# A decoder layer on one core: the rounding offset is carried through TensorE's turns, each norm's last step stands on ScalarE, and both halves of a level are one VectorE product

## Chip, core and metric

The kernel runs on one core of one Trainium2 chip. The metric is the device time of one execution in microseconds (us); lower is better. The engines are TensorE (PE; PEld is its weight load), VectorE (DVE), ScalarE (ACT), GpSimd (POOL) and SyncE (SP, which here only issues DMAs). Each engine runs its own instructions in the order in which the program lists them and waits on semaphores that others raise.

## What is computed

x holds 8 batches of 256 tokens with 256 channels. Three sublayers follow each other, each with a residual and a layer norm:

```python
x = layernorm(x + attn(x))      # gated linear attention, 4 heads, quantised projections
x = layernorm(x + xattn(x, c))  # cross attention, 16 heads, 77 context tokens
x = layernorm(x + ffn(x))       # router, 2 of 8 experts, and a shared expert
# in attn, each of q, k, v, the gates and the output passes through
xn = x * rsqrt(mean(x*x) + 1e-8) * norm_w
s  = 127 / clip(max|xn|, 1e-5)
xq = clip(round(xn * s), -128, 127) / s          # then xq @ wq.T, wq rounded to -1, 0, 1
# scan over the tokens, for each head: S = exp(g_t) * S + k_t v_t ; o_t = q_t S
```

## The kernel before

Tokens stand on the partitions, two tiles of 128 for a batch. The program has two parts. In the first, eight batches pass through attention (`quantise`, `turn`, `project`, `gates`, `levels`, `outputs`), then `cross` and `router`; batches overlap, and a table `PLAN` gives each step of each engine a due time, from which `weave` makes one list for each engine. The table sets only the order; the engines run as fast as their waits let them. In the second part the experts run: `shared` (8 jobs), `tiles` (39 tiles of 128 tokens) and `final`.

`quantise`: GpSimd multiplies x by five norm weights (L694), ScalarE scales by s and adds 12582912.0 (`ROUND`), which rounds to whole numbers (L1233), and VectorE subtracts `ROUND` again into bf16 `xi` (L1571). `turn` transposes `xi` on TensorE, two projections to a PSUM bank (L839), and ScalarE copies the banks to `xT` (L1242). The output projection does the same with `yw`, `yi` (L1702, L1705 on VectorE, L950 on TensorE).

`levels` replaces the scan by products that grow in width h = 1, 2, ... 64. At each level TensorE forms a block of scores (`s`n, L911 and L916); then VectorE multiplies one half of the columns of Q by gates (`m`n, L1638) while GpSimd multiplies the other half of k (`k`n, L707), and the next level's scores wait for both. VectorE also makes the gates of the next level (`t`n, L1641).

Each layer norm ends with one Newton step for the inverse root in four small VectorE operations (L1471 to L1477) and the norm's application to x on VectorE (L1666, two tiles).

Between the last `outputs` and the experts stands a tail. SyncE waits for the last batch's attention and its norm's ScalarE step (`rs2`), then loads 27 expert weight matrices into the space that attention has used (L657). ScalarE rounds each to bf16 (`hi`, L1392), seven low halves are made on VectorE (`lo`, L1766) and twenty on GpSimd (L737); `hi` of matrix q waits for `lo` of matrix q-2. `warm` matmuls (L782) have no result that is used: they stand at planned places in TensorE's list. `shared` starts behind all that `PLAN` holds (L1063 turns x, L1079 is the first product).

## Time and profile before

| | |
|---|---|
| median of three runs | 869.18 us (867.1 to 869.79) |
| the profiled execution | 866.45 us, of which the span from first to last instruction is 864.6 |
| TensorE, VectorE, ScalarE, GpSimd busy | 673.5, 537.5, 394.1, 274.3 us |
| mean granted TensorE clock | 0.885 of full speed |
| chain that ended last | TensorE 53%, VectorE 25%, ScalarE 9%, DMA 4%, GpSimd 3% of the span |

A busy share is an average over stages with different limits. The granted clock has two levels, 1.00 (2.4 GHz) and 0.50 (1.2 GHz); a number between them is a mean over a stretch. Matmul ends are modelled, so a busy TensorE need not be at its peak.

### The profile page before, as it was taken

Reading aid. Unit: us, or ns where it says so; the run is one execution under the profiler, and the core shown is the slowest. Engines: PE = TensorE matmul, PEld = TensorE weight load, DVE = VectorE, ACT = ScalarE, POOL = GpSimd, SP = SyncE. Lnnn points to the kernel's source line nnn. Section 1 sums busy time; section 2 is a strip of 40 time slices with the busy share of each in tenths; the row PEclk is TensorE's granted clock in tenths of the full one; section 3 lists DMA queues with packets and bytes.
Section 4 is the critical chain, followed back from the end, with each engine's and each line's share of the span. In section 5 each row is a group of like instructions: output and inputs, shape, how many; then the busy total and the mean of one; then the engine's idle time right before and its main releaser. Section 6 shows DMA issues by size and latency. Waiting matters only on the chain.

```text
span 864.6 us, 19981 instructions
## 1 busy us (share of the span) xinstructions
PE 673.5 (78%) x7919; PEld 445.5 (52%) x7919; DVE 537.5 (62%) x1441; ACT 394.1 (46%) x844; POOL 274.3 (32%) x260
## 2 busy tenths in 40 slices
PE   0159688789899999989795787679999999999500
PEld 0026355556575656565542434468856666666300
DVE  2977898887889998665566422665533333333277
ACT  1447956755775766543246422223333444444200
POOL 4315244051422412121108820017512222222374
PEclk9989896878999999986899667799999999999855
DMA  7082000000000000000069100002301111211144
GB/s 246 0 294 67 1 3 2 2 2 2 3 2 3 2 4 2 3 3 2 1 229 374 55 0 6 1 11 99 111 19 62 62 56 56 61 52 62 50 135 137
DMA packets 39878, 49.30 MB, mean 57 GB/s; under 512 B 5649, under 2 KB 31983, under 8 KB 39788
## 3 DMA queue, kind: packets, MB, share of 16 engines
q1 hardware_dynamic: 34796, 37.51, 13.0%
q0 software_dynamic: 3072, 8.39, 3.1%
q10 hardware_dynamic: 1920, 2.13, 0.7%
q8 instruction: 65, 1.06, 0.5%
q14 instruction: 25, 0.20, 0.1%
HBM read 31.51 MB, written 16.52 MB: 56 GB/s over the span
## 4 chain that ended last, share of the span: by engine, by line
PE 53%; DVE 25%; ACT 9%; DMA 4%; issue 4%; POOL 3%; SPq 1%; ACTq 0%; POOLq 0%; DVEq 0%
PE psum L1133 11%; PE psum L1155 6%; PE psum L1010 4%; PE psum L1079 3%; PE psum L782 3%; PE psum L1093 3%; POOL early L763 2%; PE psum L911 2%; PE psum L989 2%; PE psum L1143 2%; PE psum L1013 2%; PE psum L941 2%; DVE st L1547 2%; PE psum L976 1%; DVE late L1728 1%
## 5 line engine op out<-in xcount | busy, mean ns | idle before, releaser
L1133 PE MATMUL psum<-early,late 128*128 x468 | 107.4, 379 | 1.3 <-issue 1.2
L707 POOL TENSOR_TENSOR early<-early 128x256 f32<-128x256 f32 x56 | 42.8, 763 | 180.3 <-PE psum L911 147.7
L753 POOL TENSOR_TENSOR late<-late 128x512 bf16<-128x512 f32 x39 | 42.5, 1090 | 145.6 <-ACT late L1441 145.6
L694 POOL TENSOR_TENSOR early<-x,early 128x512 f32<-128x512 f32 x40 | 52.6, 1326 | 66.4 <-DVE early L1571 59.3
L1133 PEld LDWEIGHTS psum<-early,late 128*128 128x128 bf16 x468 | 45.8, 98 | 48.5 <-issue 2.3
L1912 DVE TENSOR_TENSOR late<-late,psum 128x512 f32<-128x512 f32 x39 | 26.9, 691 | 70.4 <-PE psum L1133 67.3
L782 PE MATMUL psum<-late,ident_bf 125*128 125x512 bf16 x229 | 68.3, 418 | 0.0
L746 POOL DMA_INDIRECT x_slots<-x,slot x32 | 31.6, 989 | 86.5 <-DVE late L1858 77.0
L1155 PE MATMUL psum<-early,late 128*128 x468 | 57.3, 273 | 0.0
L737 POOL TENSOR_TENSOR early<-early 128x1024 bf16<-128x1024 f32 x20 | 41.9, 2122 | 29.9 <-ACT early L1392 29.8
L1441 ACT ACTIVATE late<-late 128x512 bf16<-128x512 f32 x39 | 24.6, 631 | 57.6 <-DVE late L1912 57.6
L1362 ACT ACTIVATE late<-psum 77x512 f32<-77x512 f32 x64 | 34.4, 588 | 35.6 <-PE psum L1013 35.6
L1079 PE MATMUL psum<-late,early 128*128 128x256 bf16 x384 | 47.2, 279 | 2.7 <-DVE late L1887 2.7
L1010 PE MATMUL psum<-late 32*77 32x256 f32 x256 | 47.4, 455 | 1.3 <-ACT late L1362 0.8
L1155 PEld LDWEIGHTS psum<-early,late 128*128 128x128 bf16 x468 | 44.2, 98 | 4.4
L1233 ACT ACTIVATE early<-early,round_c,st 128x256 f32<-128x256 f32 x80 | 41.4, 589 | 9.4 <-DVE st L1563 7.1
L1079 PEld LDWEIGHTS psum<-late,early 128*128 128x128 bf16 x384 | 38.0, 100 | 9.6 <-DVE late L1887 3.7
L1905 DVE TENSOR_TENSOR late<-psum,late 128x256 bf16<-128x256 f32 x39 | 16.5, 424 | 41.4 <-ACT late L1430 41.4
L911 PE MATMUL psum<-early 64*32 64x32 f32 x3072 | 36.9, 203 | 6.1 <-DVE early L1650 5.8
L911 PEld LDWEIGHTS psum<-early 64*32 64x32 f32 x3072 | 31.5, 109 | 19.4 <-DVE early L1650 10.2
L1638 DVE TENSOR_TENSOR early<-early 128x256 f32<-128x256 f32 x56 | 31.1, 555 | 15.3 <-PE psum L911 9.8
L1437 ACT ACTIVATE late<-psum 128x512 f32<-128x512 f32 x39 | 23.3, 597 | 34.4 <-PE psum L1133 34.4
...
## 6 DMA issues: line engine op xcount, KB each, us to landing
...
```

The source lines that it names most:

```text
L694: e.tensor_tensor(xn[:, j].rearrange("p (i d) -> p i d", i=NT), x[:, b * NT:(b + 1) * NT, :], bcast(norm_w[:, j], NT), ALU.mult).then_inc( ...
L707: e.tensor_tensor(Kv[:, :, :, 0], Kv[:, :, :, 0], F_[:, :, :, 1:2].to_broadcast([P, DC, nb, h]), ALU.mult).then_inc(*lev_g.of(b, f"k{n}"))
L737: e.tensor_tensor(split_of(q, LO), raw_w[q], split_of(q, HI), ALU.subtract).then_inc(*w_g.of(0, f"lo{q}"))
L753: e.tensor_tensor(tl_r[k % 2], h_r[k % 2], th_r[k % 2], ALU.subtract).then_inc(*th_g.of(k, "lo"))
L782: e.matmul(banks[2], ident_bf[0:KH, :], pick[0:KH].rearrange("p n k -> p (n k)")[:, 0:512], start=True, stop=True)
L911: mm = e.matmul(heads[s0:s0 + 32, hd, to:to + 32], k[r0:r0 + DK, c, at:at + 32], queries[r0:r0 + DK, c, at:at + 32], start=True, stop=True)
L1010: e.matmul(banks[6 + k][0:S2, u * L:(u + 1) * L], xkz[32 * g:32 * g + 32, c, b, u, :], xq[32 * g:32 * g + 32, c, :], start=u == 0, stop=False)
L1079: mm = e.matmul(bank[:, 0:CH], w_part(0, k, part, d * F + f * P, P), xx[:, d, :], start=pi == 0 and d == 0, stop=pi == 2 and d == DC - 1)
L1133: mm = e.matmul(bank[:], xx[:, d, :], w_part(expert + 1, half, part, d * F, F), start=pi == 0 and d == 0, stop=pi == 2 and d == DC - 1)
L1155: mm = e.matmul(bank[:, 0:D], hT[:, q, f, :], w_part(expert + 1, 2, part, f * D, D), start=pi == 0 and f == 0, stop=pi == 2 and f == FC - 1)
L1233: e.activation(a, a, ACT.Identity, bias=round_c[:, 0:1], scale=st[:, 20 + 2 * j + i:21 + 2 * j + i]).then_inc(*quant_a.of(b, f"rd{j}{i}"))
L1362: e.activation(pT[:, c, g], banks[6 + g % 2][0:S2, :].rearrange("p (e t) -> p e t", e=2), ACT.Exp).then_inc(*x_a.of(b, f"e{2 * m + u}"))
```

## The change

ScalarE still rounds by adding `ROUND`, but nothing is subtracted before the turn. TensorE transposes the f32 numbers with the offset in them (one projection to a bank, five turns in place of three), and ScalarE subtracts `ROUND` while it copies the bank to bf16. In `outputs` the scaling and rounding move from VectorE to ScalarE as well. A layer norm's Newton step is three operations in place of four; VectorE adds one that makes -mean/std, and ScalarE applies the norm as scale and bias. Q and k of a batch stand in one buffer, so that one VectorE product of twice the width covers what L1638 and L707 did; GpSimd has no level work left. Some chains of small VectorE operations are merged. `PLAN` is new throughout, with 324 `warm` matmuls where there were 229.

```diff
-PLAN_END = 534.6
+PLAN_END = 510.7
...
-        k_r = ring("attention", 2, [P, DC, L])
+        qk_r = ring("attention", 2, [P, 2, DC, L])
+        Q_r, k_r = ([qk[:, n] for qk in qk_r] for n in range(2))
...
-        def halves(buf, h):
-            return buf.rearrange("p c (n two w) -> p c n two w", two=2, w=h)
-
-        def factors(b, h):
+        def level_pair(b, h):
+
             nb = L // (2 * h)
-            at_h = L - 2 * L // h
-            T = gate_r[b % 2] if h == 1 else tot[:, :, at_h:at_h + 2 * nb]
-            return nb, T.rearrange("p c (n two) -> p c n two", two=2)
+            qk = qk_r[b % 2]
+            data = bass.AP(qk.tensor, qk.offset + h, [list(qk.ap[0]), [DC * L - h, 2], [2 * h, DC * nb], [1, h]])
+            T = level_gates(b, h)
+            return data, T.rearrange("p (n two) -> p two n", two=2).unsqueeze(3).to_broadcast([P, 2, DC * nb, h])
+
+        def level_gates(b, h):
+            if h == 1:
+                return gate_r[b % 2].rearrange("p c l -> p (c l)")
+            return tot[:, DC * (L - 2 * L // h):DC * (L - L // h)]
...
-            def levels(b):
-                k = k_r[b % 2]
-                for n, h in enumerate(LEVELS, 1):
-                    yield
-                    nb, F_ = factors(b, h)
-                    Kv = halves(k, h)
-                    w.wait_ge(*lev_p.at(b, f"s{n}"))
-                    w.wait_ge(*(gate_a.at(b, "gate") if h == 1 else lev_v.at(b, f"t{n - 1}")))
-                    if n > 1:
-                        w.wait_ge(*lev_g.at(b, f"k{n - 1}"))
-                    e.tensor_tensor(Kv[:, :, :, 0], Kv[:, :, :, 0], F_[:, :, :, 1:2].to_broadcast([P, DC, nb, h]), ALU.mult).then_inc(*lev_g.of(b, f"k{n}"))
...
             def turn(b):
-                for g in range(3):
-                    yield
-                    js = range(2 * g, min(2 * g + 2, NORMS))
-                    bank = banks[4 + g % 2]
-                    tb = bank[:].bitcast(BF16)
-                    w.wait_ge(*prep_a.at(0, "ident"))
-                    w.wait_ge(*quant_v.at(b, f"xi{js[-1]}"))
-                    if g == 0:
+                for j in range(NORMS):
+                    yield
+                    bank = banks[4 + j % 2]
+                    w.wait_ge(ld_const, 48)
+                    w.wait_ge(*quant_a.at(b, f"rd{j}1"))
+                    if j == 0:
                         w.wait_ge(*(proj_a.at(b - 1, "zT") if b else prep_v.at(0, "mean")))
-                    if g == 1:
+                    elif j == 1:
                         w.wait_ge(*gate_v.at(b - 1, "lg"))
-                    if g == 2:
-                        w.wait_ge(*turn_a.at(b, "t0"))
-                    for j in js:
-                        for c in range(DC):
-                            for i in range(NT):
-                                o = (j % 2) * DC * L + c * L + i * P
-                                mm = e.transpose(tb[:, o:o + P], xi[:, j, i * D + c * P:i * D + (c + 1) * P], ident_bf[:])
-                    mm.then_inc(*turn_p.of(b, f"t{g}"))
+                    else:
+                        w.wait_ge(*turn_a.at(b, f"t{j - 2}"))
+                    for c in range(DC):
+                        for i in range(NT):
+                            mm = e.transpose(bank[:, c * L + i * P:c * L + (i + 1) * P], xn[:, j, i * D + c * P:i * D + (c + 1) * P], ident[:])
+                    mm.then_inc(*turn_p.of(b, f"t{j}"))
...
-                    w.wait_ge(*out_v.at(b, f"i{i}"))
-                    tb = banks[2 + i][:].bitcast(BF16)
+                    w.wait_ge(*out_a.at(b, f"w{i}"))
                     for c in range(VC):
-                        mm = e.transpose(tb[:, c * P:(c + 1) * P], yi_r[i][:, c * P:(c + 1) * P], ident_bf[:])
+                        mm = e.transpose(banks[2 + i][:, c * P:(c + 1) * P], yw_r[i][:, c * P:(c + 1) * P], ident[:])
                     mm.then_inc(*out_p.of(b, f"t{i}"))
...
             def turn(b):
-                for g in range(3):
-                    yield
-                    k = 2 if g < 2 else 1
-                    tb = banks[4 + g % 2][:].bitcast(BF16)
-                    w.wait_ge(*turn_p.at(b, f"t{g}"))
-                    w.wait_ge(*proj_p.at(b - 1, ("k", "v1", "g1")[g]))
-                    e.activation(xT[:, 2 * g:2 * g + k], tb[:, 0:k * DC * L].rearrange("p (j c l) -> p j c l", j=k, c=DC), ACT.Copy).then_inc(*turn_a.of(b, f"t{g}"))
+                for j in range(NORMS):
+                    yield
+                    w.wait_ge(*turn_p.at(b, f"t{j}"))
+                    w.wait_ge(*proj_p.at(b - 1, ("q", "k", "v1", "z", "g1")[j]))
+                    w.wait_ge(*prep_v.at(0, "unround"))
+                    e.activation(xT[:, j], banks[4 + j % 2][:].rearrange("p (c l) -> p c l", c=DC), ACT.Identity, bias=unround_c[:, 0:1]).then_inc(*turn_a.of(b, f"t{j}"))
...
                 for i in range(NT):
                     yield
+                    w.wait_ge(*out_v.at(b, "s2"))
+                    w.wait_ge(*prep_v.at(0, "round"))
+                    e.activation(yw_r[i], yw_r[i], ACT.Identity, bias=round_c[:, 0:1], scale=st3[:, 8 + i:9 + i]).then_inc(*out_a.of(b, f"w{i}"))
+                for i in range(NT):
+                    yield
                     w.wait_ge(*out_p.at(b, f"t{i}"))
                     w.wait_ge(*out_p.at(b - 1, f"o{i}"))
...
-                    e.activation(yT_r[i], banks[2 + i][:].bitcast(BF16)[:, 0:VC * P].rearrange("p (c t) -> p c t", c=VC), ACT.Copy).then_inc(*out_a.of(b, f"t{i}"))
+                    e.activation(yT_r[i], banks[2 + i][:].rearrange("p (c t) -> p c t", c=VC), ACT.Identity, bias=unround_c[:, 0:1]).then_inc(*out_a.of(b, f"t{i}"))
...
+                yield
+                w.wait_ge(*out_v.at(b, "nm"))
+                for i in range(NT):
+                    xi = x[:, b * NT + i, :]
+                    e.activation(xi, xi, ACT.Identity, bias=st3[:, 12 + i:13 + i], scale=st3[:, 14 + i:15 + i]).then_inc(*out_a.of(b, f"x{i}"))
...
                 e.tensor_tensor(tmp, r, r, ALU.mult).then_inc(*st.of(item, names[0]))
                 w.wait_ge(*st.at(item, names[0]))
-                e.tensor_tensor(tmp, tmp, v, ALU.mult).then_inc(*st.of(item, names[1]))
+                e.scalar_tensor_tensor(tmp, tmp, -0.5, v, ALU.mult, ALU.mult).then_inc(*st.of(item, names[1]))
                 w.wait_ge(*st.at(item, names[1]))
-                e.tensor_scalar(tmp, tmp, -0.5, 1.5, ALU.mult, ALU.add).then_inc(*st.of(item, names[2]))
+                e.scalar_tensor_tensor(r, tmp, 1.5, r, ALU.add, ALU.mult).then_inc(*st.of(item, names[2]))
                 w.wait_ge(*st.at(item, names[2]))
-                e.tensor_tensor(r, r, tmp, ALU.mult).then_inc(*st.of(item, names[3]))
-                w.wait_ge(*st.at(item, names[3]))
 
...
-                for j in range(NORMS):
-                    yield
-                    w.wait_ge(*quant_a.at(b, f"rd{j}1"))
-                    w.wait_ge(*turn_p.at(b - 1, f"t{j // 2}"))
-                    e.tensor_scalar(xi[:, j, :], xn[:, j, :], ROUND, None, ALU.subtract).then_inc(*quant_v.of(b, f"xi{j}"))
...
-                Q = Q_r[b % 2]
                 for n, h in enumerate([0] + LEVELS):
                     if h:
                         yield
-                        nb, F_ = factors(b, h)
-                        Qv = halves(Q, h)
+                        pair, gates_ = level_pair(b, h)
                         w.wait_ge(*lev_p.at(b, f"s{n}"))
                         if h > 1:
                             w.wait_ge(*lev_v.at(b, f"t{n - 1}"))
-                        e.tensor_tensor(Qv[:, :, :, 1], Qv[:, :, :, 1], F_[:, :, :, 0:1].to_broadcast([P, DC, nb, h]), ALU.mult).then_inc(*lev_v.of(b, f"m{n}"))
+                        e.tensor_tensor(pair, pair, gates_, ALU.mult).then_inc(*lev_v.of(b, f"m{n}"))
                         if h < 64:
-                            w.wait_ge(*lev_g.at(b - 1, f"k{n + 1}"))
-                            e.tensor_tensor(tot[:, :, L - 2 * nb:L - nb], F_[:, :, :, 0], F_[:, :, :, 1], ALU.mult).then_inc(*lev_v.of(b, f"t{n}"))
+                            T_ = level_gates(b, h).rearrange("p (n two) -> p n two", two=2)
+                            e.tensor_tensor(level_gates(b, 2 * h), T_[:, :, 0], T_[:, :, 1], ALU.mult).then_inc(*lev_v.of(b, f"t{n}"))
...
-                newton(steps_, b, mv[:, :, 1], st[3], st[2], ("m1", "m2", "m3", "m4"))
-                for i in range(NT):
-                    e.tensor_scalar(x[:, b * NT + i, :], x[:, b * NT + i, :], mv[:, i, 0:1], st[3][:, i:i + 1], ALU.subtract, ALU.mult).then_inc(*steps_.of(b, f"x{i}"))
+                newton(steps_, b, mv[:, :, 1], st[3], st[2], ("m1", "m2", "m3"))
+                e.scalar_tensor_tensor(st[2], mv[:, :, 0], -1.0, st[3], ALU.mult, ALU.mult).then_inc(*steps_.of(b, "nm"))
...
-                e.tensor_tensor(st3[:, 8:10], st3[:, 8:10], st3[:, 4:6], ALU.mult).then_inc(*out_v.of(b, "s1"))
-                w.wait_ge(*out_v.at(b, "s1"))
-                e.tensor_scalar(st3[:, 8:10], st3[:, 8:10], 127.0, None, ALU.mult).then_inc(*out_v.of(b, "s2"))
-                for i in range(NT):
-                    e.tensor_scalar(st3[:, 10 + i:11 + i], st3[:, 6 + i:7 + i], w_unit[:, 5:6], None, ALU.mult).then_inc(*out_v.of(b, f"u{i}"))
-                w.wait_ge(*out_v.at(b, "u1"))
-                for i in range(NT):
-                    yield
-                    e.tensor_scalar(yw_r[i], yw_r[i], st3[:, 8 + i:9 + i], ROUND, ALU.mult, ALU.add).then_inc(*out_v.of(b, f"w{i}"))
-                    w.wait_ge(*out_v.at(b, f"w{i}"))
-                    w.wait_ge(*out_p.at(b - 1, f"t{i}"))
-                    e.tensor_scalar(yi_r[i], yw_r[i], ROUND, None, ALU.subtract).then_inc(*out_v.of(b, f"i{i}"))
+                e.scalar_tensor_tensor(st3[:, 8:10], st3[:, 8:10], 127.0, st3[:, 4:6], ALU.mult, ALU.mult).then_inc(*out_v.of(b, "s2"))
+                e.tensor_scalar(st3[:, 10:12], st3[:, 6:8], w_unit[:, 5:6], None, ALU.mult).then_inc(*out_v.of(b, "u"))
```

Three places in the engines' lists show what the new table moves. First TensorE where the last batch's output projection stands (L950 and L956 before, L932 and L938 in the change). Before, it stands between the scores of batch 6's cross attention (L985, L989):

```order
L950 MATMUL psum<-ident_bf,early 128x128 x8
L985 MATMUL psum<-late,ident_bf 128x308 x2
L989 MATMUL psum<-late 128x154 x4
L956 MATMUL psum<-early 128x256 x8
L985 MATMUL psum<-late,ident_bf 128x308 x2
L989 MATMUL psum<-late 128x154 x4
L782 MATMUL psum<-late,ident_bf 128x512 x7
L985 MATMUL psum<-late,ident_bf 128x308 x2
L989 MATMUL psum<-late 128x154 x4
```

In the change:

```order
L1003 MATMUL psum<-late 32x256 x16
L1008 MATMUL psum<-late 32x256 x16
L1014 MATMUL psum<-late 128x256 x4
L932 MATMUL psum<-ident,early 128x128 x8
L938 MATMUL psum<-early 128x256 x8
L771 MATMUL psum<-late,ident_bf 128x512 x7
L1022 MATMUL psum<-ident,x 128x128 x4
```

The rest of batch 6's cross attention (L1003, L1008, L1014) now stands ahead of it, so behind it only batch 7's cross attention is left.

Second, TensorE between the last batch's cross attention (L1032 before, L1014 in the change: its output projection), the router (L1040 and L1047, or L1022 and L1029) and the first product of the shared expert (L1079, or L1061). Before:

```order
L1032 MATMUL psum<-late 128x256 x4
L782 MATMUL psum<-late,ident_bf 128x512
L1040 MATMUL psum<-ident,x 128x128 x4
L782 MATMUL psum<-late,ident_bf 128x512 x2
L1047 MATMUL psum<-gateT,x2T 128x8 x4
L782 MATMUL psum<-late,ident_bf 128x512
L1063 MATMUL psum<-ident,x 128x128 x8
L1079 MATMUL psum<-late,early 128x256 x48
```

In the change:

```order
L1014 MATMUL psum<-late 128x256 x4
L771 MATMUL psum<-late,ident_bf 128x512 x47
L1022 MATMUL psum<-ident,x 128x128 x4
L771 MATMUL psum<-late,ident_bf 128x512 x5
L1029 MATMUL psum<-gateT,x2T 128x8 x4
L771 MATMUL psum<-late,ident_bf 128x512 x70
L1045 MATMUL psum<-ident,x 128x128 x8
L1061 MATMUL psum<-late,early 128x256 x48
```

Where 1 + 2 + 1 `warm` matmuls (L782) stood, 47 + 5 + 70 (L771) stand.

Third, ScalarE in the tail. L1392, or L1388, is `hi`; L1372 and L1374, or L1363 and L1365, are a norm's logarithm and exponential; L1380 and L1384, or L1376 and L1380, belong to the router. Before (batch 6):

```order
L1392 ACTIVATE early<-early 128x1024 x3
L1372 ACTIVATE stx<-stx 128x2
L1374 ACTIVATE stx<-stx 128x2
L1392 ACTIVATE early<-early 128x1024 x5
L1380 ACTIVATE x2T<-psum 128x512
L1392 ACTIVATE early<-early 128x1024 x2
L1348 ACTIVATE late<-psum 128x512
L1384 ACTIVATE lg<-lg 128x16
```

In the change (batch 7), L1370 applies the norm:

```order
L1388 ACTIVATE early<-early 128x1024 x3
L1363 ACTIVATE stx<-stx 128x2
L1365 ACTIVATE stx<-stx 128x2
L1388 ACTIVATE early<-early 128x1024 x3
L1370 ACTIVATE x<-x,stx 128x256 x2
L1388 ACTIVATE early<-early 128x1024
L1376 ACTIVATE x2T<-psum 128x512
L1388 ACTIVATE early<-early 128x1024
L1380 ACTIVATE lg<-lg 128x16
L1388 ACTIVATE early<-early 128x1024 x6
```

The norm of batch 7 now stands among the weights, where that of batch 6 stood, and its application waits in ScalarE's list behind nineteen of the 27 `hi`.

## Rows read from the trace of the kernel before

**Rows 1.** Two stretches: us, busy of PE, PEld, DVE, ACT, POOL; clock; DMA.

```profile
62.00:439.00 377.00, 330.82 (x5440) 220.15 (x5438) 302.66 (x922) 228.44 (x508) 107.53 (x109) 0.89 0.03 9
543.00:865.00 322.00, 253.89 (x1931) 179.03 (x1928) 152.74 (x355) 103.17 (x236) 104.46 (x103) 0.90 0.21 65
```

**Rows 2.** Groups by line and shape: VectorE operations that go or move.

```profile
L1571 DVE TENSOR_SCALAR early<-early 128x512 bf16<-128x512 f32 x40 | 23.7, 614 | 3.0 <-ACT early L1233 3.0
...
L1702 DVE TENSOR_SCALAR early<-early,st 128x512 f32<-128x512 f32 x16 | 8.6, 536 | 0.2
...
L1705 DVE TENSOR_SCALAR early<-early 128x512 bf16<-128x512 f32 x16 | 6.8, 427 | 0.5
...
L1666 DVE TENSOR_SCALAR x<-x,st 128x256 f32<-128x256 f32 x16 | 6.3, 436 | 0.3
...
L1475 DVE TENSOR_SCALAR st<-st 128x2 f32<-128x2 f32 x32 | 7.7, 240 | 1.1
```

**Rows 3.** Groups by line and shape: products of a level, a plain full-width product.

```profile
L707 POOL TENSOR_TENSOR early<-early 128x256 f32<-128x256 f32 x56 | 42.8, 763 | 180.3 <-PE psum L911 147.7 <-PE psum L916 32.6
...
L1638 DVE TENSOR_TENSOR early<-early 128x256 f32<-128x256 f32 x56 | 31.1, 555 | 15.3 <-PE psum L911 9.8 <-PE psum L916 5.2
...
L1626 DVE TENSOR_TENSOR early<-early 128x512 f32<-128x512 f32 x8 | 6.8, 855 | 0.7 <-ACT early L1294 0.5
```

**Rows 4.** Groups by line and shape: copies from PSUM and scaling on ScalarE.

```profile
L1242 ACT ACTIVATE early<-psum 128x1024 bf16<-128x1024 bf16 x16 | 16.0, 1018 | 11.0 <-PE psum L839 11.0
...
L1265 ACT ACTIVATE early<-psum,st 128x512 f32<-128x512 f32 x16 | 10.6, 683 | 0.9 <-PE psum L866 0.9
...
L1233 ACT ACTIVATE early<-early,round_c,st 128x256 f32<-128x256 f32 x80 | 41.4, 589 | 9.4 <-DVE st L1563 7.1 <-DVE st L1561 2.0
```

**Rows 5.** One stretch, `warm` matmuls alone: us, busy of PE and PEld, clock.

```profile
62.00:439.00 377.00, 38.86 (x137) 12.18 (x137) 0.89 0.03 9
```

**Rows 6.** TensorE in order of time: start, us, what, wait before.

```profile
230.52 0.61 PE L839 MATMUL psum<-ident_bf,early 128*128 128x128 bf16 x8
...
427.60 1.09 PE L970 MATMUL psum<-ident,x 128*128 128x128 f32 x4 [1.03 <-DVE st L1688]
...
462.57 2.00 PE L1032 MATMUL psum<-late 128*128 128x256 f32 x8 [1.97 <-DVE late L1744]
...
464.41 3.40 PE L782 MATMUL psum<-late,ident_bf 125*128 125x512 bf16 x15
480.58 1.11 PE L1040 MATMUL psum<-ident,x 128*128 128x128 f32 x4 [12.77 <-DVE x L1666]
...
538.79 1.06 PE L1063 MATMUL psum<-ident,x 128*128 128x128 f32 x4
...
542.82 2.55 PE L1079 MATMUL psum<-late,early 128*128 128x256 bf16 x11
...
550.16 0.60 PE L1063 MATMUL psum<-ident,x 128*128 128x128 f32 x4
```

**Rows 7.** VectorE in order of time, in the tail.

```profile
446.83 1.23 DVE L1766 TENSOR_TENSOR early<-early 128x1024 bf16<-128x1024 f32 x1 [2.48 <-ACT early L1392]
...
464.61 0.69 DVE L1749 TENSOR_TENSOR x<-psum,x 128x512 f32<-128x512 f32 x1 [2.09 <-PE psum L1032]
...
469.98 2.04 DVE L1473 TENSOR_TENSOR stx<-stx 128x2 f32<-128x2 f32 x1
...
476.22 4.30 DVE L1666 TENSOR_SCALAR x<-x,stx 128x256 f32<-128x256 f32 x2
```

**Rows 8.** SyncE's queue in order of time: the first of 27 weight loads.

```profile
439.05 0.37 SPq L657 DMA_DIRECT2D early<-in_sw1T  x1
```

**Rows 9.** GpSimd in order of time: low halves of the weights, first and last.

```profile
457.36 23.02 POOL L737 TENSOR_TENSOR early<-early 128x1024 bf16<-128x1024 f32 x11 [26.87 <-ACT early L1392]
...
501.22 2.12 POOL L737 TENSOR_TENSOR early<-early 128x1024 bf16<-128x1024 f32 x1
```

**Rows 10.** One stretch of eight us after TensorE had sat still.

```profile
480.50:488.50 8.00, 7.80 (x26) 5.36 (x27) 0.37 (x3) 4.98 (x7) 5.04 (x3) 0.50 0.00 0
```

355 lines of the change are left out of this document (168 added, 187 removed), and 188 rows, old and new, of the table PLAN.

## The prediction

> **What bounds the kernel now.** I read the stretches first, to see which engine is full in which part. From 62 to 439 us eight batches pass; TensorE is busy 331 of 377 us, VectorE 303 (80%), ScalarE 228 (61%), GpSimd 108 [rows 1]. TensorE's share misleads: 137 `warm` matmuls are 39 us of it [rows 5], so its own work is 292 us, 77%. Neither engine is full: the stage is a weave of chains, and the chain that ended last in the whole span is one half TensorE, one quarter VectorE (table of the profile). From 543 us the experts run, TensorE 254 of 322 us at a clock of 0.90 [rows 1]; the change leaves them as they are.
>
> Then I read the three engines in order of time between 427 and 543 us, the tail. Batch 6's cross attention begins at 427.60 and its output projection ends at 464.57 [rows 6], 37.0 us. The weight loads start at 439.05 [rows 8]. GpSimd's low halves run from 457.36 to 503.34 [rows 9]. Batch 6's norm starts at 464.61, one of its 128x2 operations takes 2.04 us, and its application, two tiles, 4.30 us, to 480.52 [rows 7]; TensorE had waited 12.77 us for it and then turns at half pace [rows 6]. Only now does batch 7's cross attention begin, and the first product of the experts comes at 542.82 [rows 6]. So two cross attentions with their norms stand one behind the other after the loads begin: 542.8 - 439.0 = 103.8 us. This is the stage in which I expect the change to decide.
>
> **The tail in the change.** The order rows put all of batch 6's cross attention ahead of the last output projection, so the loads, call their start t0, begin with only batch 7's left. I walk its chain from t0:
> - The norm of `outputs` must still be applied, on ScalarE now: two operations like L1233 (128x256, two pointers, 589 ns [rows 4]) and a small VectorE one of 0.2 us like L1475 [rows 2], with the hand-overs some 2.3 us.
> - Cross attention as batch 6's, 37.0 us [rows 6]. The output projection that stood in its middle is gone (eight turns and eight products, an estimate of 2 us from eight turns in 0.61 us at full clock [rows 6]); three low halves now stand between its maxima on VectorE, 1.23 us each with the wait for their `hi` [rows 7], 3 to 4 us. Together 38, so t0 + 40.
> - The norm, beside GpSimd's low halves as batch 6's was: 464.61 to 476.22 is 11.6 us [rows 7], and then 1.2 us on ScalarE in place of 4.30: t0 + 53. The application stands behind nineteen `hi`, the last of which waits for seventeen low halves, ten of them GpSimd's. Those start 18 us behind t0 now [rows 8, 9], and by my estimate six later in the change, since the norm's application (2.3) and batch 7's first copies stand ahead; ten at 2.1 us (11 in 23.02 [rows 9]) and 3 us of stalls then end near t0 + 48. It is close.
> - Router: four f32 turns 1.1 us [rows 6], a copy like L1265 0.68 [rows 4], a narrow f32 product of about two turns' length, maximum, subtraction and exponential at some 0.2 us like L1475 [rows 2], and five hand-overs; an estimate of 5 us: t0 + 58.
> - Seventy `warm` matmuls where one stood. They run at 3.40/15 = 0.227 us each at full clock [rows 6], 15.9 us; at half clock twice that, 31.7. After TensorE had sat still for 12.77 us, the eight us behind it ran at 0.50, that is 1.2 GHz [rows 10]. In the change it sits still for less, because 47 `warm` matmuls stand in that wait. I take the first 8 us at half clock, and the other 52 at full: 20 us, t0 + 78.
> - Turn, high and low part of x: 3.3 us (538.79 to 542.82 is 4.0 at half clock [rows 6]): t0 + 81.3.
>
> The weights end just ahead of that. GpSimd's twenty low halves take 46 us with their gaps (457.36 to 503.34 [rows 9]), so they end near t0 + 71, and ScalarE's last `hi` with them. With t0 unchanged the first product falls at 439.0 + 81.3 = 520.3, 22.5 us earlier. It would also find TensorE at full clock: four f32 turns take 1.06 us at 538.79 and 0.60 at 550.16 [rows 6], so some 3 us of work at half pace gain 1.5 us. Together -24.
>
> **What shifts t0.** Per stage of eight batches:
> - VectorE loses L1571 (23.7), L1702 and L1705 (8.6 + 6.8) and 32 applications of a norm (16 are L1666 with `st`, 436 ns; 32 make 14.0) [rows 2]: 53 us. The wide product is the price that no row shows. Below, it is L1638's own 555 ns (nothing added, if the second half runs in the shadow of a fixed cost); above, L1626 with 855 ns, a product of that width [rows 3]. I take 690, nearer to the middle since much of L1638's mean comes from GpSimd's work beside it, which goes: 56 x 0.135 = 7.6 us. Bounds 0 to 17. Newton's operation less and the operation for -mean/std cancel at 240 ns each [rows 2]. Net -45 us, of which about 40 in this stage: 80% busy becomes 70%.
> - GpSimd loses L707, 42.8 us [rows 3], of which nothing hangs once VectorE makes both halves.
> - ScalarE gains per batch: copies 5 x 0.683 (L1265, a pointer and 128x512 from PSUM) against 2 x 1.018 + 0.59, +0.8; two roundings of `outputs`, +1.2; four applications, +2.4 [rows 4]. 4.4 x 8 = 35 us, 61% becomes 70%.
> - TensorE turns f32 in place of bf16, 28 a batch: 0.60/4 against 0.61/8 us at full clock [rows 6], 224 x 0.074 = 17 us. At half clock, 1.09/4 against twice 0.076, 27 us. It also takes the second half of batch 6's cross attention into this stage, at most half of its 37 us, 18. So its own work goes from 292 to 327 or 337 of 377 us, 87 to 89%.
>
> The two pull against each other. If VectorE's relief counted at its share of the chain, a third of 45 us, t0 would come 15 us earlier. If TensorE binds in half of the stage, its 35 to 45 us more count by half, 20 us later. Between them lies 39 us of `warm` matmuls, which stand in TensorE's waits and which the order has about as often as before; real work that falls into such a wait costs nothing as long as the `warm` matmul is what fills the rest. I take 0, ends -15 and +20.
>
> A page rule speaks against the moves to ScalarE. The Trainium skill (Perfetto Trace Analysis, Optimizing Scalar/DVE Operations) has it that VectorE is faster where one of its performance modes is to be had, and that work should go to ScalarE where VectorE is saturated. The trace agrees with the first half: 0.589 us against 0.436 for one application [rows 2, 4]. With 80% against 61% [rows 1] it half agrees on the second; if all 32 applications lay on the path, the move would cost 32 x 0.153 = 4.9 us, and the sum would be 847.
>
> For GpSimd's neighbours the Trainium skill (SBUF — State Buffer, Who interferes with whom) says that a VectorE instruction with two SBUF inputs waits for a whole GpSimd instruction that reads SBUF, and ScalarE never does. The trace agrees (2.04 us for a 128x2 beside low halves of 2.1 us [rows 7, 9]); the new Newton steps have two such inputs and keep the wait, and the application on ScalarE escapes it. No term above needs this.
>
> **Sum.** 866.45 - 24 + 0 = 842.5 us, against the profiled execution; the median of the runs lies 2.7 above that, so I say 842 to 843: 842.5.
>
> **Rivals.**
> - Relief wins: t0 comes 15 us earlier, or half of that and the seventy `warm` all run at full clock (-4 in the tail): 823 to 831. For it speaks VectorE's 80%; against it that TensorE gains what VectorE loses. 18%.
> - TensorE binds half-way, t0 + 15: 857. For it speak 87 to 89% of own work, against it the 39 us of `warm`. 16%.
> - The tail is slow: all seventy `warm` at half clock (+12), or GpSimd's low halves hold the nineteenth `hi` and with it the norm (as long as TensorE idles there): 853 to 855. For it [rows 10]; against it the 47 `warm` in the wait. 9%.
> - The other side: TensorE binds throughout the stage and the `warm` matmuls, which can't be skipped, add to its work. Its 35 to 45 us more then count whole, less some 10 of waits filled: t0 + 30, 872. It decides from t0 + 27 on. A wide product of 1.2 us would work the same way on VectorE (56 x 0.65 = 36 us), but both rows of [rows 3] are below that. 11%.
> - The change does nothing: tail and stage cancel, t0 + 22 to 27: 5%.
>
> **How the numbers follow.** The forecast, 834 to 851, has 41%. The range 822 to 862 adds both middle rivals and the slow tail, and leaves out the last two and some of the relief beyond 15 us. A measurement of this kernel can tell about 0.3%, 2.6 us, from no change. Faster takes the forecast and the first three rivals, 84%; within 0.3% 5%; slower 11%.
>
> **What the profile after would show.** The first weight load near 439 (424 to 459 for the two ends), the first product of the experts about 81 us behind it; 70 `warm` matmuls in about 20 us with a clock that rises within them; L1621 at 0.56 to 0.86 us; VectorE near 70% and TensorE above 90% with its `warm` from 62 us to the loads. The forecast is wrong if the first load moves by more than 15 us, if TensorE's waits in the stage are all behind ScalarE's copies (L1223), or if the `hi` behind which the norm is applied come later than the norm.

## The result, and the profile after

The changed kernel takes 820.2 us (817.4 to 824.4), the kernel before 868.1 on the same chip (866.7 to 869.8): a ratio of 0.945 (0.940 to 0.950). The forecast was 842.5, with a range from 822 to 862. The direction was right; the gain is 48 us where 26 were forecast, and the time lies below the range.

The profiled execution took 822.25 us (span 820.4). I cut both spans at the two marks that the forecast uses, the first weight load and the first product of the experts:

| | before | forecast | after |
|---|---|---|---|
| first weight load (t0) | 439.05 | 439 (424 to 459) | 433.67 |
| from there to the experts' first product | 103.8 | 81.3 | 67.5 |
| from there to the end of the span | 321.8 | 320.3 | 319.3 |

So 36.3 of the 44.2 us of span came in the tail, 5.4 in the attention part, 2.5 in the experts. Two stretches of the changed kernel, which answer to [rows 1], with the columns named:

```profile
core 0: us, PE busy (x) PEld busy (x) DVE busy (x) ACT busy (x) POOL busy (x), PEclk, DMA share, GB/s
62.00:434.00 372.00, 343.12 (x5590) 226.10 (x5588) 259.85 (x774) 261.27 (x571) 65.56 (x53) 0.96 0.02 7
500.00:820.00 320.00, 251.41 (x1934) 178.42 (x1934) 152.18 (x352) 103.11 (x236) 105.31 (x103) 0.91 0.21 66
```

VectorE is busy 260 of 372 us and ScalarE 261, 70% each, both as forecast. TensorE is busy 343 us, at a clock of 0.96 where it was 0.89. Of that, the `warm` matmuls (L771, which answers to [rows 5]):

```profile
62.00:434.00 372.00, 42.73 (x152) 13.67 (x152) 0.96 0.02 7
```

TensorE's own work is thus 300 us. The forecast said 327 to 337. The groups by line, the wide product first (against [rows 3]), then the f32 turns, ScalarE's copies and the norm's application (the figure behind the busy time is the mean from start to end of one operation, in ns; matmuls overlap, so for TensorE the busy time is the one to add up):

```profile
L1621 DVE TENSOR_TENSOR early<-early 128x512 f32<-128x512 f32 x56 | 41.8, 746 | 16.4 <-PE psum L895 13.6 <-PE psum L900 2.2
...
L824 PE MATMUL psum<-ident,early 128*128 128x128 f32 x160 | 27.9, 314 | 11.1 <-DVE late L1504 6.5 <-ACT early L1215 1.8 <-DVE early L1608 1.6
...
L1223 ACT ACTIVATE early<-psum,unround_c 128x512 bf16<-128x512 f32 x40 | 26.0, 681 | 12.7 <-PE psum L824 12.5
...
L1370 ACT ACTIVATE x<-x,stx 128x256 f32<-128x256 f32 x16 | 8.7, 592 | 6.7 <-DVE stx L1648 6.7
```

The tail begins with the load on SyncE's queue (against [rows 8]):

```profile
433.67 0.37 SPq L658 DMA_DIRECT2D early<-in_sw1T  x1
```

TensorE in order of time behind it, against [rows 6]:

```profile
435.99 0.63 PE L952 MATMUL psum<-ident,x 128*128 128x128 f32 x4
...
466.68 2.00 PE L1014 MATMUL psum<-late 128*128 128x256 f32 x8
...
468.51 10.31 PE L771 MATMUL psum<-late,ident_bf 125*128 125x512 bf16 x47
...
481.14 0.66 PE L1022 MATMUL psum<-ident,x 128*128 128x128 f32 x4 [2.32 <-ACT x L1370]
...
483.53 15.27 PE L771 MATMUL psum<-late,ident_bf 125*128 125x512 bf16 x70
...
498.64 0.60 PE L1045 MATMUL psum<-ident,x 128*128 128x128 f32 x4
...
501.14 5.44 PE L1061 MATMUL psum<-late,early 128*128 128x256 bf16 x48
```

Batch 7's cross attention begins 2.3 us behind the load and its output projection (L1014) ends at 468.68: 32.7 us. The 47 `warm` fill the norm's time but for 2.3 us. The 70 take 15.1 us, 0.216 each, at full clock throughout:

```profile
483.50:498.60 15.10, 15.10 (x72) 6.93 (x72) 0.35 (x2) 7.83 (x8) 15.10 (x8) 1.00 0.01 2
```

VectorE in the same norm (against [rows 7]), then ScalarE:

```profile
468.71 0.69 DVE L1722 TENSOR_TENSOR x<-psum,x 128x512 f32<-128x512 f32 x1 [2.09 <-PE psum L1014]
...
477.92 2.04 DVE L1648 SCALAR_TENSOR_TENSOR stx<-stx 128x2 f32<-128x2 f32 x1
```

```profile
480.00 1.09 ACT L1370 ACTIVATE x<-x,stx 128x256 f32<-128x256 f32 x2 [3.07 <-DVE stx L1648]
...
494.72 1.06 ACT L1388 ACTIVATE early<-early 128x1024 bf16<-128x1024 f32 x1 [1.03 <-POOL early L726]
...
495.80 1.28 ACT L1392 ACT_TABLE_LOAD   x1
```

The operation for -mean/std takes 2.04 us beside GpSimd's low halves and the application follows it at once; ScalarE had waited 3.07 us for it, so the nineteen `hi` ahead were not what held it. The last `hi` ends at 495.8 and ScalarE's table load behind it at 497.1, 1.6 us ahead of the first turn of x for the experts: the weights' chain and TensorE's chain end nearly together.

### The profile page after: what moved, and what is told of

Read it like the earlier page. It is cut to its first block, busy times and chain, and to the rows that moved or that the text cites. A ratio compares the mean times of both kernels' runs of the same rounds, so it can differ in the third digit from the quotient of the medians.

```text
span 820.4 us, 19920 instructions
## 1 busy us (share of the span) xinstructions
PE 675.2 (82%) x8014; PEld 446.7 (54%) x8014; DVE 476.7 (58%) x1262; ACT 429.0 (52%) x908; POOL 233.4 (28%) x204
## 4 chain that ended last, share of the span: by engine, by line
PE 59%; DVE 19%; ACT 11%; DMA 4%; issue 3%; POOL 2%; SPq 1%; ACTq 0%; DVEq 0%; POOLq 0%
PE psum L1115 12%; PE psum L1137 6%; PE psum L771 4%; PE psum L992 4%; PE psum L1075 3%; PE psum L1061 2%; PE psum L971 2%; PE psum L895 2%; PE psum L1125 2%; POOL early L752 2%; PE psum L1014 2%; DVE late L1701 2%; PE psum L958 2%; PE psum L995 2%; PE psum L924 1%
## 5 line engine op out<-in xcount | busy, mean ns | idle before, releaser
L771 PE MATMUL psum<-late,ident_bf 125*128 125x512 bf16 x324 | 82.8, 385 | 1.5 <-DVE x L1683 1.5
L704 POOL TENSOR_TENSOR early<-early 128x512 f32<-128x512 f32 x16 | 18.6, 1162 | 162.1 <-DVE early L1658 162.1
L1621 DVE TENSOR_TENSOR early<-early 128x512 f32<-128x512 f32 x56 | 41.8, 746 | 16.4 <-PE psum L895 13.6
L1061 PE MATMUL psum<-late,early 128*128 128x256 bf16 x384 | 45.1, 272 | 3.1 <-DVE late L1860 3.1
L771 PEld LDWEIGHTS psum<-late,ident_bf 125*128 125x128 bf16 x324 | 30.0, 99 | 31.8 <-issue 3.3
L1137 PEld LDWEIGHTS psum<-early,late 128*128 128x128 bf16 x468 | 44.2, 98 | 4.5
L992 PE MATMUL psum<-late 32*77 32x256 f32 x256 | 42.3, 405 | 3.9 <-ACT late L1353 2.7
L1061 PEld LDWEIGHTS psum<-late,early 128*128 128x128 bf16 x384 | 36.8, 97 | 9.1 <-DVE late L1860 4.2
```

The costliest lines, as they stand in the source:

```text
L771: e.matmul(banks[2], ident_bf[0:KH, :], pick[0:KH].rearrange("p n k -> p (n k)")[:, 0:512], start=True, stop=True)
L992: e.matmul(banks[6 + k][0:S2, u * L:(u + 1) * L], xkz[32 * g:32 * g + 32, c, b, u, :], xq[32 * g:32 * g + 32, c, :], start=u == 0, stop=False)
L1061: mm = e.matmul(bank[:, 0:CH], w_part(0, k, part, d * F + f * P, P), xx[:, d, :], start=pi == 0 and d == 0, stop=pi == 2 and d == DC - 1)
L1137: mm = e.matmul(bank[:, 0:D], hT[:, q, f, :], w_part(expert + 1, 2, part, f * D, D), start=pi == 0 and f == 0, stop=pi == 2 and f == FC - 1)
L1621: e.tensor_tensor(pair, pair, gates_, ALU.mult).then_inc(*lev_v.of(b, f"m{n}"))
```

## The experiments

Each ran beside the kernel before on one chip. "Ratio" is to that kernel, with its 95% interval; t0 and the experts' first product come from the one profiled execution. Kernels whose attention part is the same (the changed kernel, and those without `warm` in the tail or in the last cross attention) had t0 at 433.7, 430.6 and 429.3, so 4 us there cannot be read from one profile. Differences in us between kernels are worked out from the ratios, a hundredth being 8.7 us; their intervals leave some 5 us open. "To the product" is the time from t0 to the experts' first product.

| kernel | ratio | t0 | to the product |
|---|---|---|---|
| the change | 0.945 (0.940 to 0.950) | 433.7 | 67.5 |
| o_crosslate | 1.005 (1.001 to 1.009) | 432.6 | 120.1 |
| o_late_no70 | 0.989 (0.984 to 0.994) | 427.2 | 107.1 |
| u_all | 0.976 (0.971 to 0.982) | 458.4 | 70.1 |
| u_bf16 | 0.975 (0.969 to 0.981) | 454.4 | 67.5 |
| u_poolk | 0.958 (0.951 to 0.966) | 439.1 | 69.1 |
| u_dvenorm | 0.962 (0.956 to 0.968) | 441.6 | 70.1 |
| u_twohalf | 0.951 (0.944 to 0.957) | 434.2 | 67.5 |
| s_busy | 0.956 (0.950 to 0.963) | 440.0 | 67.5 |
| s_turn2 | 0.961 (0.952 to 0.969) | 445.4 | 67.5 |
| s_nowarm | 0.995 (0.990 to 0.999) | 482.9 | 67.5 |
| t_notail | 0.947 (0.942 to 0.952) | 430.6 | 65.9 |
| t_nocross7 | 0.961 (0.953 to 0.968) | 429.3 | 79.0 |
| b_warm | 0.994 (0.990 to 0.998) | 438.5 | 94.8 |
| b_norm | 1.014 (1.007 to 1.021) | 447.6 | 101.6 |
| b_wide | 1.011 (1.007 to 1.014) | 456.1 | 104.0 |

My theory, once the result was known, was that the order and TensorE's clock made the gain and that I had priced parts of the tail at half clock; its rival was that VectorE's relief made it.

**o_crosslate.** Batch 6's cross attention back behind the loads, by its due times and all that follows it:

```diff
+PLAN_END += 42
+for _e in PLAN:
+    for _s in ("cross", "router"):
+        if _s in PLAN[_e]:
+            for _b in (6, 7):
+                PLAN[_e][_s][_b] = [at + 42 for at in PLAN[_e][_s][_b]]
...
```

> The changed kernel with batch 6's cross attention put back where it stood before: its scores behind the last output projection's turns, batch 7's cross attention and the experts behind it, with the same 27 extra warm matmuls in its gaps as before. All operations stay as in the change. Theory 'order': a whole cross attention with its norm (33 to 40 us) lies behind the weight loads again, and the loads start at most 5 us earlier because the attention part is rid of it; 820 + 30 to 36 = 850 to 856 us. Rival 'relief' (the cheaper operations make the time, the place of the cross attention follows): at most 10 us slower, 820 to 830.

The whole gain was gone. But part of that is an artefact, seen on TensorE:

```profile
535.08 15.27 PE L780 MATMUL psum<-late,ident_bf 125*128 125x512 bf16 x70
...
552.69 5.44 PE L1070 MATMUL psum<-late,early 128*128 128x256 bf16 x48
```

The seventy stand in the way here: ScalarE's last `hi` had ended at 505.1, 30 us before they began. **o_late_no70** takes them out:

```diff
+PLAN["tensor"]["warm"] = [at for at in PLAN["tensor"]["warm"] if at < 494]
```

> The kernel with batch 6's cross attention put back behind the weight loads, now also without the 70 warm matmuls behind the router, which there only stood in the way (the weights were ready at 507, the seventy began at 535). What is left is the price of the order alone. Theory 'order': the first product comes at 538 to 541 in place of 552.7, with the router's turns and the first products partly at half clock; 858 to 864, so the place of one cross attention is worth 38 to 44 us with all cheaper operations kept. Rival 'the seventy made it': below 845.

```profile
427.22 0.37 SPq L669 DMA_DIRECT2D early<-in_sw1T  x1
...
534.30 7.55 PE L1072 MATMUL psum<-late,early 128*128 128x256 bf16 x48
```

It came as "order" had it: 0.989 against 0.945, some 38 us for the place of one cross attention, with every cheaper operation kept. From the load to the product it is 107.1 us, no shorter than the 103.8 before: the whole gain of the tail hangs on that place. t0 is at 427.2 and 432.6 in these two, where the kernels that take the whole of batch 6's cross attention ahead of the loads have it at 429.3 to 433.7. The means lie 1 us apart, less than one profile can tell, so the second half of it cost the attention part little or nothing, where I had charged up to 18.

**u_all, u_bf16, u_poolk, u_dvenorm.** The operations undone in the new order, together and one by one. The core of each:

```diff
-mm = e.transpose(bank[...], xn[...], ident[:])
+e.tensor_scalar(xi[:, j, :], xn[:, j, :], ROUND, None, ALU.subtract)   # VectorE
+mm = e.transpose(tb[...], xi[...], ident_bf[:])
...
-e.tensor_tensor(pair, pair, gates_, ALU.mult)
+e.tensor_tensor(pair[:, 0], pair[:, 0], gates_[:, 0], ALU.mult)   # VectorE
+e.tensor_tensor(pair[:, 1], pair[:, 1], gates_[:, 1], ALU.mult)   # GpSimd
...
-e.activation(xi, xi, ACT.Identity, bias=..., scale=...)
+e.tensor_scalar(x[...], x[...], mv[:, i, 0:1], st[3][:, i:i + 1], ALU.subtract, ALU.mult)
```

> The changed kernel's order, with three of its operations undone at once: VectorE subtracts the offset again and TensorE turns bf16; GpSimd makes the product of k and VectorE only that of Q; VectorE applies the norms. The quantisation of the outputs stays on ScalarE and Newton has three steps. Theory 'order': the new order is worth most of the 48 us by itself, and VectorE at 75 to 80 per cent in the attention part costs 5 to 15 of it; 825 to 835. Rival 'relief': without the relief batch 6's cross attention comes late and the attention part is longer by a good part of VectorE's 45 us; 850 to 865.

> The changed kernel with the carried offset alone undone for the five projections: VectorE subtracts it into bf16 behind ScalarE's rounding (40 operations of 0.6 us, a hop more between ScalarE and TensorE), TensorE turns bf16, ScalarE copies without a bias. The outputs keep the carried offset. All three undone at once put the loads 24.8 us later (458.4 against 433.7). Theory 'hop' (what the relief gives is a shorter chain ahead of TensorE): this part carries half of it or more, loads 12 to 20 us later, 832 to 842. Rival 'busy' (the 24.8 us spread by VectorE's busy time, 24 of 45 us, less the 17 that the f32 turns cost TensorE): 3 to 8 us, 823 to 828.

> The changed kernel with GpSimd's product of k back beside VectorE's product of Q (both 128x256); all else as in the change. Theory 'relief by hops': the two halves ran side by side and the slower of them (0.76 us on GpSimd) is about the wide product's 0.746 us, so little changes; 818 to 824. Rival 'neighbour': GpSimd's work beside VectorE's slows both (L1638 took 0.555 with up to 1.36 us) and stands in front of GpSimd's norm products; 8 us or more slower, 828 to 835.

> The changed kernel with the norms applied by VectorE again, right behind Newton's steps; three Newton steps stay. Theory 'hop': one hop less (VectorE to ScalarE) and 0.44 in place of 0.59 us each, so the attention part is not slower by more than 2 us; in the tail the application beside GpSimd's low halves takes 4.3 in place of 1.1 us, with TensorE at full clock a loss of about 2 to 3 us that the weights' chain hides; 819 to 824. Rival 'busy': 14 us more for VectorE bring a third of them, 824 to 828.

All four are slower than the change beyond their intervals, and each has its effect at t0. My "order" theory gave the operations 5 to 15 us; u_all says 27, and its 850.9 us lie at the near end of the rival's 850 to 865. The theory fell on that point: order and operations are both needed. At t0 the two pull against each other: u_all has it 19 us later than the kernel before (458.4 against 439.05), and the operations take 25 of that back. The offset carried through the turns is the largest part, 26 us, a little beyond what "hop" had. GpSimd's product costs 12, as "neighbour" had it, and VectorE's norm 14, more than either theory. One by one they add up to 52, together to 27, so none of the three figures is a price by itself. And all four kernels keep an order that was made for the new operations; what an order made for the old ones would give was not run. In u_bf16's attention part (from 62 us to t0):

```profile
62.00:454.00 392.00, 349.59 (x5587) 225.75 (x5586) 276.95 (x806) 258.42 (x571) 65.82 (x52) 0.92 0.02 8
```

VectorE is at 71%, far from full, and TensorE, whose turns are now the shorter ones, is busy longer than in the change (350 against 343 us), at 0.92.

**s_busy, s_turn2.** What in u_bf16 is VectorE's time, and what could f32 turns cost TensorE?

```diff
+e.tensor_scalar(xi[:, j, :], xn[:, j, :], ROUND, None, ALU.subtract)   # xi has no reader
...
-for c in range(DC):
+for c in list(range(DC)) * 2:
```

> The changed kernel with VectorE's 40 subtractions of the offset back in their places, into a buffer that nobody reads; TensorE still turns the f32 numbers and waits for ScalarE alone. So VectorE's work is there again and the hop is not. With both, the loads came 20.8 us later (454.4 against 433.7) and the time was 23 us longer, though TensorE's turns were the shorter bf16 ones. Theory 'hop' (TensorE waits for one engine more at each turn): loads within 6 us of the change, 820 to 828. Rival 'queue' (24 us more in VectorE's list delay what stands behind them): loads 12 us or more later, 833 to 845.

> The changed kernel with each of the five projections' turns done twice into the same bank: 160 f32 turns more on TensorE (20 a batch), nothing else. At 0.15 us each that is 24 us at full clock, 48 at half; it prices what the f32 turns in place of bf16 can have cost. Theory 'TensorE has slack' (the turns fall into waits that warm matmuls fill today): loads less than 8 us later, 820 to 829. Rival 'TensorE binds' (its own work is 88 per cent of the attention part): all of it counts, loads 20 to 28 us later, 840 to 850.

s_busy lies between the two theories, at the edge of "hop": t0 at 440.0 is 6 to 11 us later than in the three kernels above, against 21 to 25 for u_bf16. So VectorE's queue can account for at most half of u_bf16's loss (in both runs GpSimd's next norm products wait for the subtraction too). I put the rest down to TensorE's wait for one engine more, but that is by elimination, and the traces do not bear it out at the turns themselves. TensorE's turns from 62 us to t0, first in u_bf16, then in the change:

```profile
L828 PE MATMUL psum<-ident_bf,early 128*128 128x128 bf16 x140 | 14.3, 239 | 5.0 <-DVE early L1619 3.6 <-ACT early L1227 1.2 <-DVE early L1570 0.2
...
L824 PE MATMUL psum<-ident,early 128*128 128x128 f32 x140 | 22.6, 298 | 2.4 <-DVE early L1608 1.6 <-ACT early L1223 0.8
```

Behind the subtraction (L1570) they sat still for 0.2 us. How the rest of the loss comes about stays open. s_turn2's group of turns, twice the number in the change:

```profile
L824 PE MATMUL psum<-ident,early 128*128 128x128 f32 x320 | 45.0, 294 | 9.5 <-DVE late L1504 6.5 <-ACT early L1215 1.8 <-DVE early L1608 1.1
```

17.1 us more of TensorE than the 27.9 above put t0 later by 12 to 16 and the time up by 13. Between its two theories again: TensorE's time does count in this order, for two thirds or more.

**u_twohalf.** The wide product as two on VectorE, so width alone:

> The changed kernel with the one wide product of a level as two on VectorE, 128x256 each, right behind each other; GpSimd stays out. It prices the width: 0.746 us for the wide one against two at 0.41 to 0.43 that start one after the other. Theory 'neighbour' (GpSimd's part was what cost 10 us when it was put back): 0.1 us more in each of 56 levels at most, loads 0 to 4 us later, 820 to 825. Rival 'VectorE per operation': the second operation and its start cost as much as GpSimd's did, 828 to 832.

```profile
L1621 DVE TENSOR_TENSOR early<-early 128x256 f32<-128x256 f32 x56 | 26.9, 480 | 15.1 <-PE psum L895 12.2 <-PE psum L900 2.1
...
L1622 DVE TENSOR_TENSOR early<-early 128x256 f32<-128x256 f32 x56 | 24.6, 439 | 0.0
```

0.48 and 0.44 against 0.746 us, 9.7 us more of VectorE in all, and no change that can be told (0.951 and 0.945, intervals overlapping). So what u_poolk lost is not the width; it is GpSimd's part in the levels, either as a second engine to wait for or beside VectorE. These two were not told apart. u_poolk's two halves:

```profile
L709 POOL TENSOR_TENSOR early<-early 128x256 f32<-128x256 f32 x56 | 44.2, 790 | 161.4 <-PE psum L909 125.7 <-PE psum L914 35.7
...
L1636 DVE TENSOR_TENSOR early<-early 128x256 f32<-128x256 f32 x56 | 30.3, 541 | 16.0 <-PE psum L909 12.8 <-PE psum L914 3.1
```

GpSimd's half, the slower, takes 0.04 us more than the wide product; 56 times that is 2.5 us of the 12.

**s_nowarm.** The 142 `warm` ahead of the last output projection left out:

```diff
+PLAN["tensor"]["warm"] = [at for at in PLAN["tensor"]["warm"] if at > 440]
```

> The changed kernel without the 142 warm matmuls that stand ahead of the last output projection; the 182 behind it stay. Theory 'clock': they keep TensorE from sitting still, the granted clock of the attention part falls from 0.96 to below 0.85 and the loads start 15 to 35 us later; 835 to 855. Rival 'fill': TensorE's own work keeps it awake and the warm matmuls only use up waits; 818 to 823, or a few us less if some of them stood in the way.

```profile
62.00:482.80 420.80, 361.97 (x5431) 252.40 (x5446) 259.85 (x772) 262.69 (x571) 65.35 (x53) 0.80 0.02 7
```

Less 1.8 us of `warm` behind the last output projection, the same own work takes 360 us of TensorE at a clock of 0.80, where it took 300 at 0.96. t0 is 49 us later and nearly the whole gain is gone (0.995). That is "clock", and more of it than the theory had. This is the run that says most on the attention part. It does not say why the change has 0.96 there and the kernel before 0.89: the kernel before has nearly as many `warm` in that stretch (137 against 152), and it was not run without them.

**t_notail, t_nocross7.** The same line with `at < 481` (the last 122 out) and with `not 440 < at < 481` (60 around batch 7's cross attention out).

> The changed kernel without the last 122 warm matmuls (47 behind the last cross attention, 5 and 70 around the router). Theory 'clock': TensorE sits still for 12 and 14 us, the router's turns and the first 8 us or so of the experts run at half clock; 2 to 5 us slower, 822 to 825. Rival 'in the way': the last weights are ready at 497.1 and the seventy end at 498.6, so without them the first product comes 1.5 us earlier; 818 to 819.

> The changed kernel without the 60 warm matmuls that stand around and within the last batch's cross attention; the 142 ahead and the 122 behind stay. In the change that stage ran at full clock, 32.7 us from its first turn to the end of its output projection, where I had reckoned with 38 from the kernel before. Theory 'clock': without them TensorE waits 1 to 2 us at each of its eight hand-overs, falls to half clock, and the stage takes 40 to 46 us as the last one before did (484.8 to 530.7); the weights' chain (last one ready at 497) hides little, since the 122 behind come after; 826 to 835. Rival: the stage waits for ScalarE and VectorE, not for TensorE; within 3 us.

Without the last 122 nothing changes that can be told. TensorE shows why: the turn of x comes after 12.42 us of standing still at half pace, the product starts 65.9 us behind the load, 1.6 sooner, and the first 48 products then take 7.62 us, not 5.44.

```profile
478.03 1.12 PE L1024 MATMUL psum<-ident,x 128*128 128x128 f32 x4 [12.42 <-ACT x L1372]
...
496.45 7.62 PE L1063 MATMUL psum<-late,early 128*128 128x256 bf16 x48
```

Neither "clock" nor "in the way" shows in the time; both are there, 2.2 us lost and 1.6 won, and nearly cancel. Without the 60 "clock" held: 14 us slower by the ratios, the last cross attention takes 46.3 us, 431.97 to 478.24:

```profile
431.97 1.09 PE L954 MATMUL psum<-ident,x 128*128 128x128 f32 x4 [0.57 <-DVE lg L1735]
...
474.46 3.78 PE L1016 MATMUL psum<-late 128*128 128x256 f32 x8 [2.10 <-DVE late L1719]
...
508.30 5.44 PE L1063 MATMUL psum<-late,early 128*128 128x256 bf16 x48
```

and one and the same stretch, 449 to 460 us, reads so, first without them, then in the change:

```profile
449.00:460.00 11.00, 9.50 (x36) 4.79 (x37) 5.10 (x7) 6.42 (x9) 3.39 (x2) 0.50 1.07 373
```

```profile
449.00:460.00 11.00, 10.99 (x67) 5.74 (x66) 4.88 (x5) 9.40 (x14) 5.29 (x3) 1.00 1.07 374
```

0.50 against 1.00, that is 1.2 against 2.4 GHz; ScalarE is busy 6.4 us of it in place of 9.4.

**b_warm.** The kernel before with 34 `warm` more in its tail:

```diff
+PLAN["tensor"]["warm"] = sorted(PLAN["tensor"]["warm"] + [PLAN["tensor"]["cross"][7][6] - 0.01] * 16 + [PLAN["tensor"]["router"][7][0] - 0.01] * 18)
```

> The kernel before, with 34 warm matmuls more in its tail: 16 ahead of the last batch's turn of the maxima (TensorE sat still for 3.1 us there and ran 18 us at half clock behind it) and 18 behind the last cross attention's output projection (4 us still, then half clock). Nothing else is changed. Theory 'clock in the tail': the 25 us or so at half clock run at full clock, 8 to 11 us faster, 858 to 861. Rival: the half clock there is hidden by waits for ScalarE (2.7 to 3.5 us between its exponentials), within 2 us of before.

From the first load to the experts' first product, before and with them:

```profile
439.05:542.82 103.77, 76.70 (x440) 40.05 (x440) 42.51 (x67) 43.16 (x60) 42.90 (x21) 0.77 0.40 138
```

```profile
438.50:533.30 94.80, 75.13 (x475) 39.59 (x475) 42.58 (x67) 43.15 (x60) 42.92 (x21) 0.90 0.44 151
```

0.994: a gain of 5 to 6 us, somewhat less than forecast; in the profiled execution, the fastest of its ten, the tail is 9 us shorter, at 0.90 in place of 0.77. The half clock in the old tail had its price.

**b_norm, b_wide.** One part alone in the old order: the norm's last step on ScalarE, or the wide product.

```diff
-e.tensor_scalar(x[...], x[...], mv[:, i, 0:1], st[3][:, i:i + 1], ALU.subtract, ALU.mult)   # VectorE
+e.scalar_tensor_tensor(st[2], mv[:, :, 0], -1.0, st[3], ALU.mult, ALU.mult)
+e.activation(xi, xi, ACT.Identity, bias=..., scale=...)   # ScalarE, one step behind
...
-e.tensor_tensor(Kv[:, :, :, 0], ...)   # GpSimd
-e.tensor_tensor(Qv[:, :, :, 1], ...)   # VectorE
+e.tensor_tensor(pair, pair, gates_, ALU.mult)   # VectorE
```

> The kernel before, in its old order, with the norm's last step alone moved: VectorE makes -mean/std after its four Newton steps, ScalarE applies it with scale and bias, one step behind in its list. In the new order undoing this cost 8 us at the loads and 2.5 in the tail. Theory 'worth the same by itself': 6 to 12 us faster, 855 to 861. Rival 'only in an order made for it': the hop to ScalarE costs what VectorE saves; within 3 us of before.

> The kernel before, in its old order, with the level's products alone changed: one VectorE product of 128x512 for Q and k, GpSimd without level work. In the new order undoing this cost 5 us at the loads and 10 in all. Theory 'worth the same by itself': 5 to 10 us faster, 857 to 862. Rival 'VectorE is the fuller one there' (80 against 70 per cent busy): the 0.2 us more in each of 56 products eat it; within 3 us of before.

Both theories failed: each part alone makes the old kernel slower, by 1.4 and 1.1%. b_wide's attention part to its t0:

```profile
62.00:456.00 394.00, 345.55 (x5423) 228.24 (x5440) 300.25 (x922) 229.32 (x508) 65.63 (x53) 0.84 0.03 9
```

VectorE has no less to do there in sum than before (300 us), t0 has gone to 456.1, and TensorE's clock from 0.89 to 0.84. (This profile is of the slowest of b_wide's four runs, 882.9 us against a median of 875.3, so its 17 us at t0 are more than the 9 by the ratio.) Why the same operations gain 5 to 12 us at t0 in one order and lose there in the other was not tried further.

## Why the prediction was wrong, step by step

- **What decides.** "This is the stage in which I expect the change to decide": right, 36 of 44 us. The order of the two cross attentions was read rightly, and o_late_no70 shows it.
- **The walk from t0** is the step that failed, in size: 81.3 where 67.5 was measured. In "Together 38, so t0 + 40" the 38 were 32.7. Batch 6's cross attention, from which I took 37, had run its first 8 us mostly at half clock. Its first turns took 1.09 us [rows 6] against 0.63 in the change, and its first product 3.78 against 1.99; that stretch and that product before, then the product in the change:

```profile
427.60:436.00 8.40, 7.59 (x36) 5.45 (x37) 4.86 (x14) 1.79 (x4) 1.09 (x1) 0.59 0.00 0
```

```profile
429.38 3.78 PE L976 MATMUL psum<-late 128*128 128x256 f32 x8 [0.69 <-ACT late L1348]
```

```profile
437.31 1.99 PE L958 MATMUL psum<-late 128*128 128x256 f32 x8
```

From the first turn to the first scores the change is 2.3 us shorter, behind that 2.0; the output projection had stood in both parts. The 3 to 4 us for low halves between the maxima did not come: the maxima follow each other at 2.0 us with them, as without. A cross attention at half clock takes 46.3 (t_nocross7), so the `warm` around and within it weigh more than these terms. "I take the first 8 us at half clock, and the other 52 at full: 20 us" was 15.1: after a wait of 2.3 us for the norm the clock stayed at 1.00. "Router ... 5 us" was 2.4, as TensorE's list has the seventy `warm` right behind the router's product (L1029), and they do not wait for the maxima and the exponential: a misreading of the order. The norm (13) was 12.5, the last turn (3.3) 2.5. Sum 67.5 in place of 81.3, or 14 of the 22 us that the forecast missed; t0 has 5 more, the experts 1, and the other 2 are the profiled execution against the median (the sum is one of a profiled execution, which was taken for the median although that was said to lie 2.7 above).
- **"I take 0, ends -15 and +20"** for t0 came out at -5. That is near, but by luck, since the terms behind it were mis-sized. VectorE's relief was capped at 15, as "a third of 45 us"; no row shows the third, the table has a quarter for the whole span. Undone, the operations cost 25 us at t0 (u_all), and the offset alone 21, though by s_busy at most half of that is VectorE's queue. The other term, "its own work goes from 292 to 327 or 337", is where the method failed: I added pieces to a busy time taken at a clock of 0.89. Measured were 300 at 0.96, with more work in it, and 360 at 0.80 without `warm` (s_nowarm). The single price in it was fair: the f32 turns are busy 27.9 and 11.3 us in the change, the bf16 ones 14.3 and 7.2 before, 17.7 us less, where 17 to 27 were forecast.
- **"The `warm` matmul is what fills the rest"**: they count for far more than filling. I saw "about as often as before" and stopped there; 142 of them in this order are worth 43 us of the time (49 at t0).
- **The wide product** was taken at 690 ns and measured 746; u_twohalf says that its size does not matter.
- **The page's rule against ScalarE.** The Trainium skill (Perfetto Trace Analysis, Optimizing Scalar/DVE Operations) has VectorE faster where one of its performance modes is available, and finds that moving work to ScalarE may make sense where VectorE is saturated. Which mode VectorE's application runs in, no row shows. In u_dvenorm VectorE is at 70% in the attention part, so not saturated, and its application is the shorter by 0.1 us in the first norm (0.47 us for the `st` form against 0.59), yet the kernel is 14 us slower with it: here the measurement decides against the rule, though b_norm goes the rule's way in the old order. In the tail, beside GpSimd's low halves, VectorE's is the longer one, 4.31 us for two against ScalarE's 1.09, and costs 2.6 of the 14 us (70.1 against 67.5 to the product):

```profile
L1641 DVE TENSOR_SCALAR x<-x,st 128x256 f32<-128x256 f32 x16 | 6.8, 470 | 0.3
```

```profile
485.63 4.31 DVE L1641 TENSOR_SCALAR x<-x,stx 128x256 f32<-128x256 f32 x2
```

- **GpSimd's neighbours.** Here the Trainium skill (SBUF — State Buffer, Who interferes with whom) was borne out: the new operation for -mean/std, with two inputs in SBUF, took 2.04 us beside GpSimd's low halves and 0.16 in the norm ahead of them, and ScalarE's application beside them its usual 1.09 for two:

```profile
434.21 0.16 DVE L1648 SCALAR_TENSOR_TENSOR st<-st 128x2 f32<-128x2 f32 x1
```

- **The rivals.** "Relief wins" (823 to 831) was nearest. Its second form, half of 15 us at t0 and the seventy at full clock, names two things that came (5.4 and 4.9 us); the cross attention and the router, 8 us more, it has at the forecast's prices. "TensorE binds" did not come; "all seventy at half clock" did not either.

What stays open: what in a table makes a part gain or lose, that is, the difference between b_norm, b_wide and their counterparts; by what path the subtraction costs more than VectorE's time; and whether GpSimd in the levels costs by its own wait or by what it does to VectorE.
